# VectorE's order in a cross attention: both halves' keys ahead of the turned copies, the second half's values behind its shift

**Profile.** How to read it: one execution, slowest core, us unless ns; L and a number is a source line. 1 busy time by engine, 2 the same in 40 slices (tenths; PEclk the granted TensorE clock), 3 DMA queues, 4 the chain that set the end, 5 groups by cost and what they waited for, 6 DMA issues and landing times.

```text
span 353.1 us, 5637 instructions
## 1 busy us (share of the span) xinstructions
PE 308.1 (87%) x1742; PEld 238.5 (68%) x1742; DVE 294.5 (83%) x743; ACT 215.0 (61%) x504; POOL 196.2 (56%) x233
## 2 busy tenths in 40 slices
PE   8759496898999999599777989898899999999993
PEld 5557395796765566464436865575798779989872
DVE  1898999997987999999999999999949446745945
ACT  4567323334164958667698548888565876756742
POOL 2599996775415062889979898979702800100111
PEclk9958599899999999879999999999999999999998
DMA  7930000000000003565645545536200000000011
GB/s 195 405 161 4 1 0 3 0 1 2 0 2 1 0 0 128 158 186 152 212 144 167 178 130 164 186 124 175 65 2 0 2 0 3 1 0 2 1 32 30
DMA packets 12853, 26.62 MB, mean 75 GB/s; under 512 B 1375, under 2 KB 2527, under 8 KB 12567
## 3 DMA queue, kind: packets, MB, share of 16 engines
q1 hardware_dynamic: 12823, 26.25, 23.2%
HBM read 25.59 MB, written 0.66 MB: 74 GB/s over the span
## 4 chain that ended last, share of the span: by engine, by line
PE 37%; DVE 16%; issue 9%; ACT 7%; POOL 7%; POOLq 0%; DVEq 0%
PE ps L1904 6%; DVE arena L772 5%; DVE ps L759 5%; POOL arena L1117 5%; PE ps L1941 4%; PE ps L1929 4%; PE ps L1930 3%; PE ps L1894 2%; PE ps L1917 2%; PE ps L1918 2%; PE ps L1858 1%; PE ps L1773 1%; PE ps L1592 1%; PE ps L1781 1%; DVE stats L476 1%
## 5 line engine op out<-in xcount | busy, mean ns | idle before, releaser
L1117 POOL TENSOR_TENSOR arena<-arena 128x512 f32<-128x512 f32 x63 | 79.3, 1273 | 21.2 <-DVE arena L772 18.5
L772 DVE TENSOR_TENSOR_SCAN arena<-arena,ps 128x512 f32<-128x512 f32 x56 | 67.0, 1208 | 0.2 <-ACT arena L1394 0.2
L1164 POOL TENSOR_TENSOR rstd<-veps,mhalf 128x4 f32<-128x4 f32 (+2 forms) x6 | 5.0, 838 | 64.4 <-DVE veps L881 35.5
L1394 ACT ACTIVATE arena<-arena,neg_a 128x508 f32<-128x508 f32 x56 | 38.2, 715 | 3.8 <-DVE arena L772 3.4
L800 DVE TENSOR_REDUCE arena<-ps 128x2 f32<-128x496 f32 x32 | 21.3, 666 | 22.6 <-PE ps L1904 22.6
L1858 PE MATMUL ps<-first_in,arena 128*128 128x128 f32 x256 | 39.0, 280 | 0.8 <-POOL arena L1117 0.8
L1858 PEld LDWEIGHTS ps<-first_in,arena 128*128 128x128 f32 x256 | 32.5, 145 | 10.3 <-issue 3.8
L759 DVE TENSOR_TENSOR ps<-arena,ps 128x512 f32<-128x512 f32 x56 | 37.9, 678 | 0.5 <-PE ps L1842 0.4
L1842 PE MATMUL ps<-arena,pick_wide 96*128 96x512 bf16 x56 | 22.0, 398 | 15.2 <-DVE arena L772 13.2
L1671 PE MATMUL ps<-arena,first_in 128*128 128x128 f32 (+1 forms) x192 | 26.7, 303 | 8.6 <-POOL arena L1004 8.6
L1671 PEld LDWEIGHTS ps<-arena,first_in 128*128 128x128 f32 x192 | 25.8, 217 | 11.3 <-POOL arena L1004 11.2
(11 more groups left out here) (291 smaller groups left out, 808.0 us busy)
## 6 DMA issues: line engine op xcount, KB each, us to landing
arena<-bc_rows_dram SPq DMA_DIRECT2D x72, 256.0 KB, 3.3
fold_in<-in_fold_dram SPq DMA_DIRECT2D x1, 2056.0 KB, 12.0
late_in<-in_late_dram SPq DMA_DIRECT2D x1, 1423.5 KB, 17.0
early_in<-in_early_dram SPq DMA_DIRECT2D x1, 921.5 KB, 13.8
xres<-in_x_dram SPq DMA_DIRECT2D x1, 512.0 KB, 14.6
kv_ctx<-in_context_dram SPq DMA_DIRECT2D x1, 480.0 KB, 8.0
rows_in<-in_rows_dram SPq DMA_DIRECT2D x1, 384.0 KB, 14.9
first_in<-in_first_dram SPq DMA_DIRECT2D x1, 320.0 KB, 5.3
```

The source lines that it names most:

```text
L772: nc.vector.tensor_tensor_scan(hist[:, q % NBUF], fade[:, q % NFADE], chain(q), 0.0, ALU.mult, ALU.add).then_inc(S("scan"), 1)
L1117: tt(seen[:, q % NBUF], hist[:, q % NBUF], c_wide[:, q % NBUF], ALU.mult).then_inc(S("read_out"), 1)
L1394: act(decay.rearrange("p (b t) -> p b t", t=T)[:, :, 1:], dt[:, n, cols(g)].rearrange("p (b t) -> p b t", t=T)[:, :, 1:], ACT.Exp, scale=n ...
```

**Starting point.**

| | before |
|---|---|
| device time, median | 354.48 us |
| profiled execution, its own time | 354.9 us |
| span of its trace | 353.1 us |
| TensorE matmul busy | 308.1 us (87%) |
| VectorE busy | 294.5 us (83%) |
| ScalarE busy | 215.0 us (61%) |
| GpSimd busy | 196.2 us (56%) |
| mean granted TensorE clock | 0.952 |

**Reference program.**

```python
# attention output, residual, norm 1
x1 = layernorm(x + attn(x) @ Wout.T)
# cross attention: 16 heads of 8; each head sees every 16th context row
Q = x1 @ Wq.T + bq
K = ctx @ Wk.T + bk
V = ctx @ Wv.T + bv
Kg, Vg = K[idx], V[idx]          # idx = head + 16 * arange(m)
attn = softmax(Q @ Kg.T * 8 ** -0.5)
x2 = layernorm(x1 + (attn @ Vg) @ Wo.T + bo)
```

**Patch.** VectorE's keys of the first half are issued ahead of its first copy of turned rows, those of the second half behind that copy and ahead of the two column copies. The second half's values move from ahead of the second half's normalisation to behind its shift. No operation is added or taken away, and the other engines' programs are as they were.

```diff
+            key_rows(0)
             ve.wait_ge(S("o_rows_mm"), 4)
             nc.vector.tensor_copy(ot.rearrange("p (n i) -> p n i", i=DH)[:, :, 0:4],
                                   bank(6).rearrange("p (i n) -> p n i", n=P)).then_inc(S("o_rows"), 1)
+            key_rows(1)
             for g in range(2):
                 ve.wait_ge(S("o_cols_mm"), 4 * g + 2)
                 nc.vector.tensor_copy(otT[:, 512 * g:512 * g + 256], o_cols_bank(2 * g)).then_inc(S("o_cols"), 1)
-            key_rows(0)
             landed(1, 0, 2)
             normal(1, 0, 2)
-            key_rows(1)
             landed(1, 1, 3)
             value_rows(0)
-            value_rows(1)
...
             shifted(0)
             probabilities(0)
             shifted(1)
+            value_rows(1)
             probabilities(1)
             landed(2, 0, 2)
             normal(2, 0, 2)
```

**Forecast.** The prediction took the chain of waits through all engines as the bound, so an edit counts only where VectorE delays the next link. 354.48 - 0.45 gave 354.0 us, range 353.1 to 355.0 us.

**After the run.** The kernel needs nearly the same time, 0.18% less.

The changed kernel takes 353.7 us (median of 10 runs, 353.24 to 354.62) against 354.44 us for the kernel before (median of 10, 353.79 to 355.01). The ratio is 0.9982 with a 95% interval of 0.9973 to 0.999, so 0.64 us less (354.44 x 0.0018), between 0.35 and 0.96 us.

What follows compares the result with a forecast made beforehand.

Steps and rivals of the forecast that it cites:

- The keys fit into two gaps: Before the two turned copies, VectorE idles 0.81 and 0.80 us; each half's 0.68 us of keys fits, neutral up to 88.65 us.
- The freed 0.68 us is worth 0.45 us on the chain: Behind the first normalisation, 0.68 us of keys goes; the second half's turns fall from 0.89 to 0.44 us, the rest hidden.
- The moved values delay the second half's probabilities by 0.2 us: Behind the second shift, 0.64 us of values enters a 0.46 us gap, delaying probabilities about 0.2 us and only lowering their gain.
- the values only partly under the power and one of them as enough: Ahead of the second half's normalisation, GpSimd's power covers the values only partly; one of the two is enough there.
- The later stages keep the gain: From the second normalisation on, which starts about 0.45 us earlier, the later stages shift with it.
- The slower ending that was named: Near 150 us, a shifted scan start or low-clock dip costs 1.5 us more than the gain: 355.5 us; chance of slower 0.07.

**Why the prediction was right, and by how much.**

The forecast was a gain of 0.45 us, below 0.3% of the time: 354.0 us, in a range of 353.1 to 355.0 us. The kernel came to 353.7 us, 0.64 us less by the ratio (0.35 to 0.96 us).

**The main cause.** The second half's keys no longer stand between VectorE's two normalisations. With both halves' keys moved and the values left alone, the kernel took 354.04 us against 354.49 us, and the stage, from VectorE's addition ahead of the turned rows to the second normalisation's first statistics, fell from 20.81 to 20.39 us, just as with the whole change. With only the first half's keys moved it stayed at 20.81 us and the kernel at 354.47 us. With the second half's keys made twice at the old place it rose to 21.53 us, and the kernel to 355.67 us. The second half's keys were never moved alone, so this cause rests on the difference between moving both halves' keys and moving the first half's.

**The keys fit into two gaps: right.** VectorE was idle for 0.81 and 0.80 us ahead of its copies of turned rows; with the keys there it is idle for 0.26 and 0.20 us, and the copies start as long after the addition as they did (the first 1.08 us behind its start both times, 85.49 - 84.41 and 86.16 - 85.08). The Trainium skill, "TensorE: Matmul & The Clock Gate", section "Architectural detail: the array is 16× 32×32, not 1× 128×128", gives VectorE a queue of 8 and calls it a strict FIFO; the traces agree, in that the order of VectorE's rows is the program's, and only a move in the program put the keys into the gap. No run here shows the depth of the queue.

**The freed 0.68 us is worth 0.45 us on the chain: right.** The turns behind the scores went from 0.89 to 0.44 us. The other part is hidden behind the scores, which end when they did (11.78 us behind the addition's start, 96.19 - 84.41 before and 96.86 - 85.08 after). Over the whole stage it is 0.42 us. The operation's length, 0.68 us, was not what it occupied: the next row of VectorE began 0.60 us behind its start (92.11 to 92.71), as neighbouring rows overlap by some 0.08 us.

**The moved values delay the second half's probabilities by 0.2 us: the direction was right, the size too large.** The forecast put 0.64 us of work into 0.46 us of idle time. The values' row begins in the last 0.08 us of the shift and ends in the first 0.08 us of the sum behind it, so it delays the sum by 0.60 us and has 0.46 + 0.08 = 0.54 us to do it in. Counted from the addition, the second sum of exponentials starts at 17.86 us with the values there (102.94 - 85.08) and at 17.80 us with the keys alone moved (101.52 - 83.72): 0.06 us later. It changed nothing in the end, since TensorE was still in the first half's output projection, as forecast (104.27 to 105.43 us, and the second half's probabilities were ready at 104.47 + 0.63 = 105.10 us); the stage is the same with and without that part. Moving the values alone gave 354.58 us against 354.49 us: GpSimd's power, 1.01 us, is what the normalisation waits for. The forecast had the values only partly under the power and one of them as enough; in fact both fit, as the normalisation starts 10.33 us behind the addition with the keys moved, whether one value stands ahead of it (95.41 - 85.08) or both (94.05 - 83.72).

**The later stages keep the gain: right.** From the third scan of line 768 (in the traces at 169 to 172 us) to the end every one of the six traces takes 182.20 to 182.26 us. The stretch ahead of that scan is the subject of the next paragraph.

**The slower ending that was named, a dip of TensorE's clock near 150 us that moves badly: the part with the dip does change, by 0.87 us and not 1.5 us, and in these traces it does not follow the edit.** The forecast gave no row for its 1.5 us. Its 355.5 us is the forecast time plus 1.5 us; 1.5 us more than the gain, as it was worded, would be 356.0 us. From the second normalisation's first statistics to the third scan, where the dip lies, it takes 65.68 us before and 64.81 us after, 0.87 us apart and shorter. That part should not be counted for the change: the kernels with only the values or only the first half's keys moved also take 64.81 us there, with the stage as it was, and their medians are within 0.1 us of before. Each kernel has a single trace, so it is not shown whether the edit makes the shorter part more frequent. So the difference of the two spans, 0.6 us, agrees with the medians by accident: 0.67 us more ahead of the stage, 0.42 us less in it, 0.87 us less in the dip. Whether the 0.64 us holds more than the stage's 0.42 us is open; the interval contains 0.42 us, and the keys alone, with the same stage, measured 0.46 us (0.14 to 0.78 us).

**What to carry to other kernels.**

An operation whose result is not needed yet belongs in a wait of its engine that another engine ends anyway. What the move gains is read where the next engine was held up by it: here 0.42 us of 0.68 us. Two of the three moved operations changed nothing when they moved by themselves, as another wait ended last at their old place; ask of each alone which wait stands behind it. When the effect is a tenth of a per cent, measure the stage in the trace from a row to a row, ahead of any dip of the clock, and compare it with traces in which that stage is unchanged before believing a difference of spans.

**What the hardware showed beyond what was expected.**

The dip of TensorE's clock near 150 us lasts differently long in kernels whose instructions there are the same. Read in stretches of half a microsecond, TensorE is at 1.2 GHz from about 148.3 to 155.1 us in the kernel before and from about 150.2 to 153.6 us in the changed one. The granted clock of 153.5 to 155.5 us was 0.60 before, 0.50 with the second half's keys made twice, and 0.96 to 1.00 in the other four kernels. In those two VectorE waited 0.36 and 0.39 us for a matmul of TensorE, the one that widens an input of the scan, and the stretch from the second normalisation to the third scan took 65.7 us; in the other four it took 64.8 to 64.9 us. TensorE had been idle ahead of the dip in all six, for 2.16 to 2.17 us, so the idle time does not tell the two lengths apart. In the kernel before, the clock fell about 0.7 us before the matmul that ended this idle time (148.99 us), and after the change about 1 us behind it (149.24 us). The Trainium skill, "TensorE: Matmul & The Clock Gate", section "What's actually happening", has the clock follow how busy the engine has been recently, with 1.2 GHz as the idle level; the trace agrees, as between 147 and 149 us of the kernel before TensorE was busy for 0.01 us, and the granted clock was 0.50 from about 148.3 us on. That the dip makes the 0.8 us is argued from the waits and the clocks of six traces; no kernel without the dip was tried.
